# Two reorderings in the attention slots of a linear-attention block: ScalarE's exponential and merged heads, VectorE's first values

### What is the reference?

```python
h = layernorm(x) * (1 + ca) + sa
q, k = elu(h @ Wq.T + bq) + 1, elu(h @ Wk.T + bk) + 1      # per head
v = h @ Wv.T + bv
numer = einsum('bhnd,bhnde->bhne', q, prefix(k outer v))
denom = einsum('bhnd,bhnd->bhn', q, prefix(k))
x = x + ga * (merged(numer / (denom + 1e-6)) @ Wo.T + bo)
h = layernorm(x) * (1 + cb) + sb
x = x + gb * fp4_linear(silu(fp4_linear(h, w_gate)) * fp4_linear(h, w_up), w_down)   # fp4 in blocks of 16
```

### What does the change do?

On ScalarE the first exponential stands directly behind its negative part, and the copy of the merged heads goes ahead of the copy of the scores. The exponential's place changes in slot 10, the merged heads' in slots 10 to 15. On VectorE the first values go ahead of the mask in slot 11, the one own slot that makes values; in slot 7 they stay where they were.

```diff
@@ ScalarE, attention(s)
                 if "q0" in jobs:
                     negative(g, 0)
+                    exponential(g, 0)
+                if is_own(s - 2) and s < TILES:
+                    merged_transposed(s - 2)
                 if is_own(s):
                     u = s - PAST
                     act.wait_ge(S["score_ready"], u + 1)
                     nc.scalar.activation(sT[:, u % 2, HPC:HEADS].rearrange("p h n -> p (h n)"),
                                          banks[:, 2:4].rearrange("p b n -> p (b n)"), ACT.Copy).then_inc(S["copyB_ready"], 1)
-                if "q0" in jobs:
-                    exponential(g, 0)
-                if is_own(s - 2) and s < TILES:
-                    merged_transposed(s - 2)
                 if is_own(s - 1) and s < TILES:
                     numerators_copied(s - 1)
@@ VectorE, attention(s)
                 jobs = sum(jobs, [])
+                if is_own(s) and "v0" in jobs:
+                    values(g, 0)
                 if is_own(s):
                     u = s - PAST
                     dve.wait_ge(S["score_ready"], u + 1)
@@
                 if "q0" in jobs:
                     phi(g, 0)
-                if "v0" in jobs:
+                if "v0" in jobs and not is_own(s):
                     values(g, 0)
```

### Where does the old version spend its time?

The page is one execution under the profiler, slowest core; times in us unless marked ns, Lnnn a source line. Parts: engine busy times, 40 slices in busy tenths (PEclk is TensorE's granted clock), DMA queues, the critical chain, the costliest instruction groups (busy, mean ns, idle before and its releaser), DMA issues.

```text
span 194.6 us, 3367 instructions; the slowest of 8 cores (191.0 to 194.6 us)
## 1 busy us (share of the span) xinstructions
PE 168.7 (87%) x1165; PEld 128.6 (66%) x1165; DVE 142.5 (73%) x327; ACT 100.0 (51%) x197; POOL 109.7 (56%) x139
## 2 busy tenths in 40 slices
PE   4999889999798959988996988988952998999894
PEld 4985455644476724567775767767843896898894
DVE  1468898872787980564871887698989789976983
ACT  2225979879939682281724662643163244334330
POOL 3297354599268855014168269657767875543630
PEclk9978999999999996999997999999998899999999
DMA  4999950000000000000000000000000000000012
GB/s 106 252 269 350 279 214 6 2 0 2 0 0 3 0 3 0 0 0 5 0 3 2 0 3 0 0 3 0 0 0 2 27 3 27 24 5 30 0 40 68
DMA packets 6676, 8.41 MB, mean 43 GB/s; under 512 B 514, under 2 KB 5506, under 8 KB 6660
## 3 DMA queue, kind: packets, MB, share of 16 engines
q1 hardware_dynamic: 6512, 8.19, 14.0%
q10 hardware_dynamic: 148, 0.01, 0.1%
HBM read 7.16 MB, written 1.05 MB: 42 GB/s over the span
## 4 chain that ended last, share of the span: by engine, by line
PE 29%; DVE 29%; ACT 15%; issue 13%; POOL 10%; DMA 2%; ACTq 0%; POOLq 0%; DVEq 0%
PE banks L1147 6%; PE banks L930 4%; PE banks L1096 3%; PE banks L1029 3%; DVE f_h L1465 3%; DVE f_hmax L1472 3%; DMA brow<-kv_bias 2%; DVE f_hsc L1477 2%; DVE f_xa L1435 2%; ACT ex L654 2%; ACT q_one L667 2%; ACT sT L746 2%; PE banks L991 2%; POOL f_xq L473 2%; POOL rstd L390 2%
## 5 line engine op out<-in xcount | busy, mean ns | idle before, releaser
L1096 PE MATMUL banks<-guH,f_xqTH 128*128 128x512 f32 (+1 forms) x48 | 19.1, 398 | 1.3 <-DVE f_ha L1458 1.3
L446 POOL TENSOR_SCALAR_AFFINE_SELECT sT<-sT 128x1024 f32<-128x1024 f32 x8 | 8.8, 1095 | 20.0 <-ACT sT L746 19.9
L930 PE MATMUL banks<-hT,wqkv 128*128 128x512 f32 x32 | 16.7, 663 | 2.1 <-DVE phiT L1317 2.1
L494 POOL TENSOR_TENSOR f_hv<-f_h,f_hr 128x704 f32<-128x704 f32 (+2 forms) x10 | 12.4, 1244 | 10.7 <-DVE f_hr L1480 10.7
L1096 PE MATMUL banks<-guH,f_xqTL 128*128 128x512 f32 (+1 forms) x48 | 18.0, 375 | 0.0
L1096 PE MATMUL banks<-guL,f_xqTH 128*128 128x512 f32 (+1 forms) x48 | 18.0, 375 | 0.0
L486 POOL TENSOR_TENSOR f_ha<-f_ha,f_hnsc 128x704 f32<-128x704 f32 (+2 forms) x10 | 11.5, 1150 | 9.3 <-DVE f_ha L1458 9.0
L899 PE MATMUL banks<-wqkv,hT 128*128 128x512 f32 x32 | 15.7, 615 | 0.9 <-ACT banks L636 0.9
L1317 DVE SCALAR_TENSOR_TENSOR phiT<-banks,bqk,ex 128x512 f32<-128x512 f32 x8 | 6.0, 750 | 12.9 <-ACT ex L659 12.9
L717 ACT ACTIVATE banks<-f_hv 128x704 f32<-128x704 f32 (+2 forms) x10 | 6.4, 644 | 15.9 <-POOL f_hv L494 15.9
L1147 PE MATMUL banks<-wdH,hqTH 128*128 128x256 f32 x48 | 13.3, 303 | 0.6 <-DVE X L1448 0.6
(11 more groups left out here) (171 smaller groups left out, 499.6 us busy)
## 6 DMA issues: line engine op xcount, KB each, us to landing
phiT<-x_first SPq DMA_DIRECT2D x2, 512.0 KB, 8.3
X<-x_own SPq DMA_DIRECT2D x2, 512.0 KB, 11.6
wmod_sb<-wmod SPq DMA_DIRECT2D x1, 1024.0 KB, 12.4
out<-X SPq DMA_DIRECT2D x8, 128.0 KB, 1.7
raw_d<-w_down SPq DMA_DIRECT2D x1, 704.0 KB, 11.0
raw_gu<-w_gate SPq DMA_DIRECT2D x1, 640.0 KB, 10.5
raw_gu<-w_up SPq DMA_DIRECT2D x1, 640.0 KB, 10.7
wmod_sb<-wmod SPq DMA_DIRECT2D x1, 512.0 KB, 7.7
```

The source lines that it names most:

```text
L446: nc.gpsimd.affine_select(out=b, in_=b, compare_op=ALU.is_ge, fill=0.0, base=0, pattern=[[0, HPC], [1, P]], channel_multiplier=-1).then_in ...
L494: nc.gpsimd.tensor_tensor(blocks(hv[:, T % 2, lo:hi]), blocks(h[:, T % 2, lo:hi]), per_block(hr[:, T % 4, lo // BLK:hi // BLK], (hi - lo) ...
L930: last = nc.tensor.matmul(b, wqkv[:, kc, j * P:(j + 1) * P], hT[:, g % 2, kc, :], start=(kc == 0), stop=(kc == DC - 1))
L1096: last = nc.tensor.matmul(banks[:, base + piece, 0:w], x[:, T // 2 % 2, kc, p, :], g[:, kc, lo:lo + w], start=(n == 0), stop=(n == len(pro ...
```

### How fast was the old version?

| | before |
|---|---|
| median of 3 runs | 197.0 us |
| profiled execution, its own time | 196.36 us |
| its span, slowest core | 194.6 us |
| spans of the eight cores | 191.0 to 194.6 us |
| TensorE (PE) busy | 168.7 us, 87% |
| VectorE (DVE) busy | 142.5 us, 73% |
| GpSimd (POOL) busy | 109.7 us, 56% |
| ScalarE (ACT) busy | 100.0 us, 51% |
| shares of the chain that ended last | PE 29%, DVE 29%, ACT 15%, issue 13%, POOL 10% |

### Faster or slower?

The kernel takes 191.03 us (median of 4 runs, 190.79 to 192.14) against 197.07 us before: a ratio of 0.97, with a 95% interval of 0.9661 to 0.9739. That is 6.0 us less where 3.4 were forecast, and just under the low end of the range (191.4). Ratios and intervals leave out slow executions (one die well behind the other, or a time over 1.5% above the fastest of the kernel), so a ratio can differ a little from that of the medians.

A forecast was written before the change was run, and what follows sets the result against it. TensorE was taken to set the pace, with three stops in the chain of waits. About 2.9 us from shorter stops and about 0.5 us of clock, nothing subtracted, gave 3.4 us less: 193.6 us, range 191.4 to 195.8 us.

The forecast's parts named there:

- The three stops: TensorE's waits in slots 10, 11 and 13, forecast to shrink by 0.9, nearly 1.12 and 0.9 us, about 2.9 us in sum.
- The feed-forward part: The part after the attention slots: its output starts earlier and it keeps its length.
- The clock: Products behind TensorE's stops in slots 10 and 13 run faster if shorter stops keep 2.4 GHz; counted as about 0.5 us.
- the first stop: Slot 10: TensorE idles 2.14 us for the first phi; the exponential ahead of the score copy saves about 0.9 us.
- The bound of 1.4 us: Slot 10: up to 1.4 us back if the eight matmuls behind the stop for the first phi keep 2.4 GHz.
- the third stop: Slot 13: TensorE idles 1.89 us for the merged heads; moving them ahead of a 1.00 us copy saves 0.9 us.
- the discount: Clock gain counted as only about 0.5 us, because the slowest core ends the run and cores lose differently.
- The later mask: Six slots: score copy and GpSimd's mask come 0.4 to 1 us later, but readers mostly start later; nothing subtracted.
- the rival in which TensorE needs the later mask: Six slots: 0.4 us each eats the gain; with a new low-clock stretch 198.5 us; chance of slower 0.04.

### Why was the prediction right about the order and wrong about the size?

**The main cause.** The kernel got faster by 6.0 us (197.07 to 191.03) for two reasons of about equal size. TensorE's three stops in the attention slots became shorter, and, being shorter, the two long ones, for the first phi in slot 10 and for the merged heads in slot 13, no longer lowered TensorE's granted clock for the products behind them. Before, three of eight cores ran slowly behind the first and six behind the other; after, none did. A kernel with the old order, in which TensorE filled these two stops with products nobody reads, took 194.33 us against 196.95: 2.6 us of gain from the clock (interval 1.8 to 3.3) with no result earlier. The rest, 194.33 to 191.03, is 3.3 us between medians; in the traces the order alone shortens the stretch from slot 10's scores to the feed-forward part from 50.68 us, on a core that lost no clock, to 47.89 us, that is by 2.8 us.

**The three stops: right.** The prediction said that ScalarE's score copy held the exponential and so the first phi, that another held the merged heads, and that VectorE's mask held the first values: 0.9, 0.9 and about 1.1 us, 2.9 in sum. Measured: the stop for the phi went from 2.14 to 1.37 us, that for the merged heads from 1.89 to 0.95, and that for the values, 1.12 us, vanished; 0.77 + 0.94 + 1.12 = 2.83 us. Each stop shrank in the same way when its move was made alone. The first came out a little under the forecast: the exponential reads its negative part, and so came 0.77 us sooner (it starts 0.71 us behind the negative part's start, 1.48 before) and not by the copy's whole 0.9; VectorE's mask of the scores, which ends at about the same time, would have held phi anyway. Two small items were not forecast and cancel: slot 12 gained 0.38 us, because the merged heads came sooner there too, and slot 13 gave about 0.4 us back, because TensorE then waits for the copy of the numerators, which still stands behind the score copy (the trace shows 0.20 us of it as idle). The feed-forward part kept its length, as forecast: 74.3 us on the slowest core from its first product to the end, before and after.

**The clock: the step that failed.** The prediction saw that the eight products behind the first stop ran slowly, 5.40 us at a mean granted clock of 0.79, named up to 1.4 us there and some behind the third, and then counted "about 0.5 us, because the slowest core ends the run and cores lose differently". The term measured 2.6 us. Two things were mis-sized. The bound of 1.4 us took four other products, at 0.50 us each, for the full rate; on a core that kept the clock the eight took 3.70 us, 0.46 each, so the loss is 1.70 us, and 1.65 us to the next slot's scores. Behind the third stop it is 4.05 - 2.37 = 1.68 us from the output product to the next scores.

The larger error was the discount. The time is that of the slowest of eight cores, and other cores are struck in other executions, so the core that ends last is mostly one that was struck. The granted clocks point to this: in ten executions of the kernel before, between 196.19 and 197.52 us, that core had a mean granted clock of 0.955 to 0.965 over its span each time, against 0.972 for a core that lost nothing at the stops, 0.972 to 0.982 in all four executions with the stops filled and 0.973 to 0.982 in all six of the kernel after. One execution does not show this. In the profiled one a single core lost nothing at either stop; it reached slot 10 about 2 us later than the core that ended last (68.55 against 66.53 us) and still ended only 1.0 us before it (193.6 against 194.6 us). From that trace alone the clock would have been worth 1.0 us. The order's 2.8 and the clock's 2.6 give 197.0 - 5.4 = 191.6 us, inside the measured interval (190.4 to 191.9 us); what makes up the last 0.6 us to the median is not shown.

The granted clock reads two levels, 0.50 (1.2 GHz) and 1.00 (2.4 GHz). On the slowest core of the kernel before, taken by single microseconds, it is 1.00 while TensorE stands still before 73 us, 0.92 in the microsecond from 73 us, where the eight products begin, 0.50 from 74 to 77 us, and 1.00 again from 78 us. The mean of 0.79 over 71 to 79 us is thus a mixture of the two, and 1.00 is 2.4 GHz throughout. The Trainium skill ("TensorE: Matmul & The Clock Gate", Part 1: The HAM clock gate) says that the gate follows how busy TensorE has been recently, and that one kernel meets it in another phase from run to run. The traces agree from core to core: in one execution, the same stop of 2.14 us was followed by products of 5.40 us on three cores and of 3.70 us on five. By that page of the Trainium skill the low clock is the default and activity lifts it, so filling a stop should do as well as shortening it. The kernel with the stops filled agrees, with 3.70 us for the eight products on all eight cores.

**The later mask: right.** ScalarE's copy of half the scores, and GpSimd's mask behind it, come later in the slots. The prediction subtracted nothing for it. In the trace after, the products that read the masked scores start with no wait in every slot from 11 to 16, so the rival in which TensorE needs the later mask (198.5 us) did not happen. The margin was not wide everywhere: on the slowest core GpSimd's mask ends 1.6 us before its reader at the closest.

**The parts are not independent.** With the merged heads' copy moved alone, the kernel took 196.03 us, a gain of 0.9: it shortened slot 13's stop, but stood ahead of the exponential in slot 10 and stretched that stop from 2.14 to 2.40 us, where five cores then lost clock. With only the exponential moved it took 194.07 us, with only the first values moved 195.1 us. The whole change puts the exponential ahead of both copies, and so has no such loss.

### What carries over to other kernels?

Price a stop of TensorE by its length and by the matmuls behind it: compare these with the same instructions elsewhere and on the other cores, and if they ran slowly, count that as part of the stop's cost. In a program whose slowest core counts, do not discount a loss because it strikes only some cores of one trace; look at which cores it strikes in several executions, and price it as if the core that ends last had it, as the granted clocks here say that it mostly did. When one engine's instruction moves ahead of another, check every slot in which it does so, since the same move shortened one stop here and lengthened another.

### What did the runs show that I had not expected?

Longer stops cost the clock on more cores, slot by slot. In slot 10, stops of 2.40 us (only the merged heads' copy moved) cost clock on five of eight cores, of 2.14 us on three (the kernel before) and four (only the first values moved), and of 1.37 us on none (the whole change, and only the exponential moved). In slot 13, stops of 1.89 us cost it on six cores of the kernel before, on six with only the first values moved and on three with only the exponential moved, and stops of 0.95 us on none. Length is not all: 1.89 us in slot 13 struck more cores than 2.14 us in slot 10. These are counts from one execution each.

With the losses gone, all eight cores take 47.87 to 47.90 us for the stretch. The spread of the spans after, 186.1 to 190.4 us, was made earlier: the cores begin slot 10's scores between 63.41 and 68.22 us. The clock fell there too. Read in stretches of 5 us, three cores of the kernel after keep 1.00 up to slot 10 and begin its scores at 63.41 to 64.28 us; the other five fall to between 0.62 and 0.90 in one or two stretches from 10 to 25 us and begin at 65.71 to 68.22 us. Whether the clock makes that difference was not tried, and it is not all of it: in the kernel before one core that kept 1.00 began at 65.94 us, later than two that had fallen to 0.66.
